# Fetching tokens and the second expert table by row index from POOL

### What is the reference?

```python
mod = (silu(c) @ wmod).reshape(16, 6, 1, 128)
sa, ca, ga, sb, cb, gb = (mod[:, i] for i in range(6))
ga, gb = ((2 * (g >= 0) - 1) * maximum(abs(g), 0.25) for g in (ga, gb))
h = layernorm(x) * (1 + ca) + sa
q, k = relu(h @ Wq.T + bq), relu(h @ Wk.T + bk)
v, A = h @ Wv.T + bv, sigmoid(h @ Wa.T + ba)
log_g = cumsum(log(A + 1e-6), axis=1, reverse=True)
scores = where(tril, q @ (k * exp(log_g)).T, 0)
x = x + ga * (scores @ v) / (scores.sum(-1) + 1e-6)
h = layernorm(x) * (1 + cb) + sb
w, idx = top_k(h @ Wg.T + bg, 2)                  # 2 of 8 experts
y = relu(h @ W1[e].T + b1[e]) @ W2[e].T + b2[e]   # all 8 experts
x = x + gb * sum_e(comb[:, e] * y[e])             # comb: softmax(w) at idx
```

### What does the change do?

The second expert table (w2, 128 rows of 8 KB) and the 24 tiles of x of groups 2 to 7 (128 rows of 512 bytes each) are no longer loaded by two plain DMAs of SP. POOL makes a table of row numbers with an iota, and issues one indirect DMA for w2 right after the identity is made, and 24 indirect DMAs for x after the low halves of w1. POOL also waits for both before it makes the low half of b2. The semaphore `in_rest` now counts 24 transfers, and DVE waits for all of them at the place where it waited for one.

```diff
+        rows_of = sb("rows_of", [P, G * J], mybir.dt.uint32)
...
+        rows_made = sem("rows_made")
...
         # SP
             sp.dma_start(w1[:], w1t).then_inc(in_w1, 16)
-            sp.dma_start(w2[:].rearrange("p e h n -> p (e h n)"), w2t).then_inc(in_w2, 16)
...
-                if some.start == 0:
-                    sp.dma_start(x_all[:, 2 * J:G * J, :], x_dram[:, 2 * J:G * J, :]).then_inc(in_rest, 16)
...
         # POOL, after ident
+            nc.gpsimd.iota(rows_of[:], pattern=[[P, G * J]], base=0, channel_multiplier=1).then_inc(rows_made, 1)
+            pool.wait_ge(rows_made, 1)
+            nc.gpsimd.indirect_dma_start(w2[:].rearrange("p e h n -> p (e h n)"), None, w2t,
+                                         bass.IndirectOffsetOnAxis(ap=rows_of[:, 0:1], axis=0)).then_inc(in_w2, 16)
...
+            def rows_by_index(tiles):
+                for n in tiles:
+                    nc.gpsimd.indirect_dma_start(x_all[:, n, :], None, x,
+                                                 bass.IndirectOffsetOnAxis(ap=rows_of[:, n:n + 1], axis=0)
+                                                 ).then_inc(in_rest, 16)
...
             low_of_w1(2)
             low_of_w1(3)
+            rows_by_index(range(2 * J, G * J))
             pool.wait_ge(in_b2, 16 * 2 * J)
             nc.gpsimd.tensor_copy(b2_halves[:], b2d[:]).then_inc(b2_high, 1)
             pool.wait_ge(b2_high, 1)
+            pool.wait_ge(in_w2, 16)
+            pool.wait_ge(in_rest, 16 * (G - 2) * J)
             nc.gpsimd.tensor_tensor(b2_halves[P // 2:], b2d[P // 2:], b2_halves[P // 2:].bitcast(F32),
                                     ALU.subtract).then_inc(b2_split, 1)
...
         # DVE
             normalise_in(1)
-            dve.wait_ge(in_rest, 16)
+            dve.wait_ge(in_rest, 16 * (G - 2) * J)
             with dve.Fori(0, G - 2) as g:
                 experts(g, True, True)
```

### What does the profiler show before the change?

The page is one execution under the profiler, slowest core; times in us unless marked ns, Lnnn a source line. Parts: engine busy times, 40 slices in busy tenths (PEclk is TensorE's granted clock), DMA queues, the critical chain, the costliest instruction groups (busy, mean ns, idle before and its releaser), DMA issues.

```text
span 301.0 us, 6287 instructions
## 1 busy us (share of the span) xinstructions
PE 289.3 (96%) x1945; PEld 260.4 (87%) x1945; DVE 241.4 (80%) x908; ACT 143.8 (48%) x266; POOL 63.4 (21%) x76
## 2 busy tenths in 40 slices
PE   6995999999999999999999999999999999999993
PEld 5784899998999989998999989998999989998893
DVE  3899848889689878889689878889689977887545
ACT  1532564336635564336645564336645564335440
POOL 5058003103301303103301303103301302103000
PEclk9997599999999999999999999999999999999998
DMA  7686000001000010001000010001000010001001
GB/s 248 211 239 252 0 2 2 0 2 35 0 0 0 0 35 0 0 0 35 0 0 0 0 35 0 0 0 35 0 0 0 0 36 0 0 0 35 2 1 35
DMA packets 7673, 9.33 MB, mean 31 GB/s; under 512 B 608, under 2 KB 6128, under 8 KB 7280
## 3 DMA queue, kind: packets, MB, share of 16 engines
q1 hardware_dynamic: 7088, 8.73, 8.8%
q10 hardware_dynamic: 576, 0.49, 0.7%
HBM read 7.10 MB, written 2.11 MB: 31 GB/s over the span
## 4 chain that ended last, share of the span: by engine, by line
PE 76%; DVE 16%; issue 4%; DMA 1%; POOL 1%; DVEq 0%; ACT 0%; POOLq 0%
PE y L796 34%; PE z L796 22%; PE bank_c L796 5%; PE bank_a L796 4%; PE bank_d L796 4%; PE bank_b L796 4%; DVE larger L594 3%; DVE acc L647 2%; DVE h_hi L499 1%; DVE h_lo L501 1%; PE bank_b L808 1%; DMA x_all<-x_dram 1%; DVE larger L596 1%; DVE xn L468 1%; DVE equal L592 1%
## 5 line engine op out<-in xcount | busy, mean ns | idle before, releaser
L389 ACT ACTIVATE relu<-z,column_data 128x512 f32<-128x512 f32 x128 | 85.8, 686 | 104.7 <-PE z L796 104.2
L796 PEld LDWEIGHTS y<-w,relu 128*128 128x128 f32 x1016 | 120.4, 192 | 3.8
L796 PE MATMUL y<-w,relu 128*128 128x128 f32 x1016 | 122.4, 275 | 0.0
L647 DVE SCALAR_TENSOR_TENSOR acc<-y,comb,acc 128x128 f32<-128x128 f32 x220 | 61.7, 344 | 24.4 <-PE y L796 24.3
L796 PE MATMUL z<-h_hi,w_hi 128*128 128x512 f32 x128 | 57.0, 446 | 0.1
L796 PE MATMUL z<-h_lo,w_hi 128*128 128x512 f32 x128 | 51.4, 402 | 0.0
L796 PE MATMUL z<-h_hi,w_lo 128*128 128x512 f32 x128 | 51.3, 401 | 0.0
L796 PEld LDWEIGHTS z<-h_hi,w_lo 128*128 128x128 f32 x128 | 24.6, 192 | 6.0
L276 POOL TENSOR_TENSOR v<-v,gates 128x256 f32<-128x256 f32 x16 | 11.7, 750 | 85.7 <-DVE v L514 73.9
L796 PEld LDWEIGHTS z<-h_hi,w_hi 128*128 128x128 f32 x128 | 24.8, 194 | 3.8 <-ACT relu L389 0.7
L796 PEld LDWEIGHTS z<-h_lo,w_hi 128*128 128x128 f32 x128 | 24.9, 194 | 2.7
(11 more groups left out here) (149 smaller groups left out, 412.4 us busy)
## 6 DMA issues: line engine op xcount, KB each, us to landing
gates<-gate_rows SPq DMA_DIRECT2D x1, 1792.0 KB, 12.9
out_dram<-x_all SPq DMA_DIRECT2D x7, 256.0 KB, 2.3
w<-w1t_dram SPq DMA_DIRECT2D x1, 1024.0 KB, 8.3
w<-w2t_dram SPq DMA_DIRECT2D x1, 1024.0 KB, 10.5
x_all<-x_dram SPq DMA_DIRECT2D x2, 256.0 KB, 4.2
watt<-w_att_dram SPq DMA_DIRECT2D x1, 256.0 KB, 4.1
wm<-wmod_dram ACTq DMA_DIRECT2D x1, 256.0 KB, 6.2
gates<-gate_rows SPq DMA_DIRECT2D x1, 256.0 KB, 3.2
```

Of the source, the lines that this page charges most:

```text
L389: nc.scalar.activation(relu[:, e % 2, hb, :], z_ps[hb][:], ACT.Relu, bias=b1[:, HB * e + hb:HB * e + hb + 1]).then_inc(relu_done, 1)
L647: nc.vector.scalar_tensor_tensor(out=acc[:, j, :], in0=y[:, j, :], scalar=weight, in1=acc[:, j, :], op0=ALU.mult, op1=ALU.add).then_inc(ac ...
L796: return nc.tensor.matmul(dst, lhsT, rhs, start=start, stop=stop)
```

### How long did it take before?

| what | us |
|---|---|
| median of two runs | 303.0 |
| the profiled execution: its span | 301.0 |
| PE busy | 289.3 (96%) |
| DVE busy | 241.4 (80%) |
| ACT busy | 143.8 (48%) |
| POOL busy | 63.4 (21%) |

### Faster or slower?

New time over old: 1.0955, so slower.

The changed kernel takes 332.0 us (331.89 and 332.13) against 303.0 us before: a ratio of 1.0955, with a 95% interval of 1.0912 to 1.0998, so 29 us longer. The profiled execution's span went from 301.0 to 330.1 us. The busy time of PE is the same, 289.6 against 289.3 us; that of POOL is up from 63.4 to 87.7 us. PE didn't get more work, it waited.

The account below looks back on a forecast made before the run. The prediction took PE to bound the loop over groups. To 303.0 us it added 20.9 for PE's wait, 3 for the lower clock and 1 for the prologue, giving 328 us, between 316 and 341.

Parts of the forecast that it names:

- PE bounds the loop, and what is put in front of it is paid in full: At the entry of the loop over groups: PE, busy 96% of the span, loses 20.9 us waiting for the gap.
- 1.1 us for one transfer: In POOL's series of 24 indirect transfers: each costs POOL an estimated 1.1 us, 26.4 us in all.
- POOL starts the series at 27.75 us: After POOL's last low half of w1: the 24 transfers start at 27.75 us, the last issued at 54.2.
- a later prologue: Before the loop: index table and w2 transfer stand ahead of POOL's constants and first power, costing about 1 us.
- Landing 2.3 us after the last issue: At the end of POOL's series: the last transfer, issued at 54.2 us, lands 2.3 us later, at 56.5.
- The gap 1.2 us after DVE goes on: At DVE's first turn: the gap comes 1.2 us after its start, at 57.7 us, against 36.80 when PE needed it.
- 3 us for the lower clock after the idle time: At PE's restart after idling about 20 us: a stretch at the lower clock costs about 3 us.
- DVE waits for all 24 transfers: Before DVE's first turn: DVE waits for all 24 transfers and so starts 25 us late.
- The strongest way to the other side: In POOL's series: transfers under 0.3 us each land by 37.5 us, PE loses under 2 us, 305 us; faster 1%.

### Why was the prediction right, and where its terms were off?

The prediction said 328 us, 316 to 341, and slower; the kernel takes 332.0 us. The main cause is the one it named: POOL issues 24 indirect transfers one after the other, 1.245 us each, 29.9 us in all, right before the loop over groups, and DVE waits there for all of them, so that PE stands idle for 25.9 us at its first expert output. With x back on one plain load, and w2 still fetched by index, the kernel took 303.9 us; with w2 back and x by index, 332.3 us. So the 24 transfers of x carry the loss, not the one of w2.

Point by point:

- **PE bounds the loop, and what is put in front of it is paid in full: right.** PE's busy time hardly changed (289.3 us before, 289.6 after), and its idle time grew by 28.8 of the 29.1 us. Nothing was caught up later: 28.8 us were lost by the second expert output, 29.1 at the end.
- **1.1 us for one transfer: too small, and the largest miss.** It was an estimate, twice what SP needs for a small plain transfer. Measured are 0.94 us of work and 0.30 us until the next one begins. Over 24 that is 29.9 instead of 26.4 us, 3.5 us more. It is issue time on POOL and not data: 52 GB/s moved meanwhile, with the DMA engines 19% busy, where plain loads before had moved 350 GB/s.
- **POOL starts the series at 27.75 us, as it ended its work before: 1.7 us too early.** It started at 29.47. The gates, which go through memory, let POOL go on at 20.26 instead of 18.22 us: 1.5 us of that because their store was issued later (12.76 against 11.25), 0.5 us on the way to memory and back. The prediction had allowed about 1 us for a later prologue, put down to the index table and the w2 transfer standing ahead on POOL, but had left the start of the series where it was. How much of the shift is theirs stays open. POOL's first power came 0.35 us later. With w2 loaded plainly again the store of the gates was issued at 11.44 us, nearly as before, but the series started still later, at 31.69 us, since the gates took 10.2 us through memory, and the kernel took as long (332.3 us). PE's own first hidden layer moved by 0.7 us.
- **Landing 2.3 us after the last issue: about right.** DVE was released at 61.09, 1.7 us after the last transfer left POOL and 2.7 after it began. The prediction added its 2.3 to the end, 0.6 us too much.
- **The gap 1.2 us after DVE goes on: 2.2 us measured, 63.33 less 61.09.** What was overlooked is that the same transfers release POOL's subtraction for the low half of b2. It runs beside DVE's first small copy, which took 1.21 instead of 0.16 us. With the subtraction held back until the gap was made, the copy took 0.17 us and another operation of DVE, now beside the subtraction, 1.49 instead of 0.42. The Trainium skill, in "SBUF — State Buffer", section "Who interferes with whom", states that DVE and GpSimd share a port pair with an exclusive lock: of a DVE instruction in a two-port mode and a GpSimd one, the one issued first holds it for its whole length, and a DVE instruction with two SBUF inputs contends with a GpSimd one that reads SBUF. The traces agree: POOL's subtraction had begun first both times, with 1.17 and 1.21 us still to run, and the DVE operations took 1.05 and 1.07 us longer.
- **3 us for the lower clock after the idle time: right in kind, 2.2 us measured** (from 26.67 us added at the first expert output to 28.83 at the second). PE came back at a granted clock of 0.50, and ran at 1.00 from 72 us on.
- **DVE waits for all 24 transfers: right, but the series blocks in a second way too.** With a wait for the first four tiles alone the kernel took 320.8 us: 11.2 us less, and still 17.8 more than before the change. The other 20 transfers then held up what stands behind them on POOL, and DVE waited 16.2 us for one small power. With ten of the 24 moved into an idle stretch of POOL, and the wait for all left as it was, it took 320.4 us: 11.6 us less for ten, near 1.245 us each. Both are single runs.

So 25 us were forecast as the loss and 29 came. The size of a transfer (3.5), the start (about 1.7, of which 1 had been allowed for) and the collision (1.0) were too small, the landing (0.6) and the clock (0.8) too large. That brings 24.9 to 28.7; the last 0.4 us are 0.14 us from the gap to PE's start and 0.3 us lost after the second expert output. The strongest way to the other side, transfers under 0.3 us for 305 us, didn't come: one takes four times that.

### What carries over to other kernels?

An indirect transfer is first of all work for POOL: here each one, of 128 rows of 512 bytes, took 1.25 us of its time when they followed one another. Ask what waits behind the last one, both for the data and in POOL's own program. Ten of them in an idle stretch of POOL gave back almost their whole cost (11.6 of 12.5 us); a narrower wait gave back only as much as the work behind them on POOL let it. One plain transfer covered the same 24 tiles with 0.88 us of SP's time, so rows that lie in order were better left to it.

### What did the runs show of the hardware?

- The cost hardly hung on the bytes. The one transfer of w2, 128 rows of 8 KB, took POOL 1.20 us at the start of the changed kernel, one of x, 128 rows of 512 bytes, 0.94 to 1.05 us; where w2 was loaded plainly the first transfer of x took 1.21 us. The 0.30 us between two transfers stood before every one of the series but the first (0.17), 7.2 us in all.
- One transfer of 128 rows of 512 bytes landed 2.4 us after it was issued (median of 24). The Trainium skill, in "DMA: Bandwidth & Descriptors", section "Anatomy of one DMA — SWDGE (gpsimd) path", gives about 2.0 us and the bytes over 436 GB/s for one transfer issued by GpSimd, by which 64 KB would take an estimated 2.15 us; the trace is near it. But what bounded this series was the distance of 1.25 us between transfers, and not the landing of each.
- The prologue's way of the gates through memory varies from trace to trace: the store was issued at 11.25 us before, at 12.76 after, at 11.44 with w2 plain and at 14.16 with x plain and w2 by index, and landed 3.7, 3.1, 5.4 and 1.4 us later. Differences of 1 to 2 us that begin there can't be read from one trace.
